# The first convolution of an audio tower's front end: shared frames as float32r value and remainder, both taps in one product

## The diff under test

The third tap's input frame of tile t is the first tap's input frame of tile t+1 (stride 2). A group of a layer with three taps now uses such a shared frame as the stationary side once, with the weights of both taps side by side (256 columns), so that one product adds to two neighbouring tiles; the weights' order in memory becomes tap 2, tap 0, tap 1. In layers 2, 3 and 4 this is a float32 product. In layer 1 the shared frames are also kept as a float32r value (`x0_high`, written by a second GELU on ScalarE from the same PSUM data, 3 of the 8 frames of a batch) and a remainder (`x0_low`, a subtraction on VectorE), the weight pair likewise (`pair_w`), and the product becomes three float32r products of 256 columns: high x high, high x low, low x high. A layer 0 batch now waits for the second GELU of the batch before it. The buffers lie where the expert block's weights are prepared later; the load of these weights waits until the loop's groups are done.

```diff
@@ sync engine
+            sp.wait_ge(conv_done, BEFORE_TAIL)
             for pair, src in (((wg_a, wg_b), gate), ((wu_a, wu_b), up)):
@@ tensor engine: batch_multiply, multiply
                 pe.wait_ge(terms_copied, m + 1)
-                wait(pe, act0_done, m)
+                wait(pe, high0_done, m)
...
+                def product(t, wide, frame, block, first=False, final=False):
+                    return nc.tensor.matmul(prod[g.bank][:, P * t:P * (t + wide)], src[:, P * frame:P * frame + P],
+                                            cw[:, base + block:base + block + wide, :].rearrange("p k c -> p (k c)"),
+                                            start=first, stop=final, skip_group_check=True)
+
+                def split_pair(t, high, low, final):
+
+                    o = prod[g.bank][:, P * t:P * (t + 2)]
+                    w = pair_w[:, g.layer - 1]
+                    nc.tensor.matmul(o, high, w[:, 0, :], start=False, stop=False, skip_group_check=True)
+                    nc.tensor.matmul(o, high, w[:, 1, :], start=False, stop=False, skip_group_check=True)
+                    return nc.tensor.matmul(o, low, w[:, 0, :], start=False, stop=final, skip_group_check=True)
...
-                    for k in range(taps):
-                        at = (first + k) % g.wrap if g.wrap else first + k
-                        last = nc.tensor.matmul(prod[g.bank][:, P * t:P * t + P], src[:, P * at:P * at + P],
-                                                cw[:, BLOCK0[g.layer] + k, :], start=(k == 0), stop=(k == taps - 1))
+                    at = [(first + k) % g.wrap if g.wrap else first + k for k in range(TAPS[g.layer])]
+                    final = t == g.tiles - 1
...
+                    if t == 0:
+                        product(t, 1, at[0], TAP_BLOCK[0], first=True)
+                    product(t, 1, at[1], TAP_BLOCK[1])
+                    if final:
+                        last = product(t, 1, at[2], TAP_BLOCK[2], final=not split)
+                    elif g.layer == 1:
+                        b, k = at[2] // BATCH_T, at[2] % BATCH_T // 2
+                        split.append((t, x0_high[:, b, k, :], x0_low[:, b, k, :]))
+                    else:
+                        product(t, 2, at[2], TAP_BLOCK[2])
+                if g.layer == 1:
+                    pe.wait_ge(pair_low, 1)
+                    pe.wait_ge(low0_done, g.batch)
+                for k, (t, high, low) in enumerate(split):
+                    last = split_pair(t, high, low, k == len(split) - 1)
                 last.then_inc(conv_done, 1)
@@ scalar engine: gelu0, and once before the loop
+                nc.scalar.activation(x0_high[:, b % 5, :, :], c0_ps[:, 0, 0:SPLIT1 * P].rearrange("p (k l) -> p k l", l=P), ACT.Gelu,
+                                     bias=col[:, 8:9], scale=col[:, 0:1]).then_inc(high0_done, 1)
...
+            nc.scalar.activation(pair_w[:, 0, 0, :], cw[:, 0:2, :].rearrange("p k c -> p (k c)"), ACT.Copy).then_inc(pair_high, 1)
@@ vector engine: ahead of a slot's other work, for the batch of two slots ago; and pair_rest(0), low_frames(0, 0) once
+            def low_frames(b, m):
+
+                dve.wait_ge(high0_done, m + 1)
+                t0 = BATCH_T * (b % 5)
+                whole = early[:, t0 * P:(t0 + BATCH_T) * P].rearrange("p (k two l) -> p two k l", two=2, l=P)[:, 0, 0:SPLIT1, :]
+                nc.vector.tensor_tensor(x0_low[:, b % 5, :, :], whole, x0_high[:, b % 5, :, :], ALU.subtract).then_inc(low0_done, 1)
```

More of the change, by code:

```diff
@@ L52 @@
 BLOCKS, EARLY_BLOCKS = 16, 6
+TAP_BLOCK = [1, 2, 0]
+SPLIT1 = 3
 EPS = 1e-5
@@ L363, in audio_tower @@
         gu_rest = [wg_b_r[:, :], wu_b_r[:, :]]
+        pair_w = wg_a_r[:, 0:4 * P].rearrange("p (l part w) -> p l part w", part=2, w=2 * P)
+        x0_high, x0_low = (b[:, 0:5 * SPLIT1 * P].rearrange("p (b k l) -> p b k l", k=SPLIT1, l=P) for b in (wg_b_r, wu_a_r))
         rest_high = x2_r[:, 0:2 * HC * P].rearrange("p (k w) -> p k w", k=2)
@@ L389, in audio_tower @@
         cmean_step, cw_ready = sem("cmean_step"), sem("cw_ready")
+        pair_high, pair_low = sem("pair_high"), sem("pair_low")
+        high0_done, low0_done = sem("high0_done"), sem("low0_done")
         staged, stage_turned, stage_copied, gram_x = (
@@ L546, in multiply @@
                     pe.wait_ge(norm_done, g.bank_free + 1)
-                src, taps = acts[g.layer - 1], TAPS[g.layer]
+                src, base = acts[g.layer - 1], BLOCK0[g.layer]
+                def product(t, wide, frame, block, first=False, final=False):
[8 more added lines that the diff above has]
+                    return nc.tensor.matmul(o, low, w[:, 0, :], start=False, stop=final, skip_group_check=True)
+                split = []
                 for t, first in enumerate(g.inputs):
@@ L550, in multiply @@
                         batch_turn(*between)
-                    for k in range(taps):
-                        at = (first + k) % g.wrap if g.wrap else first + k
-                        last = nc.tensor.matmul(prod[g.bank][:, P * t:P * t + P], src[:, P * at:P * at + P],
-                                                cw[:, BLOCK0[g.layer] + k, :], start=(k == 0), stop=(k == taps - 1))
+                    at = [(first + k) % g.wrap if g.wrap else first + k for k in range(TAPS[g.layer])]
+                    final = t == g.tiles - 1
+                    if TAPS[g.layer] == 2:
+                        product(t, 1, at[0], 0, first=t == 0)
+                        last = product(t, 1, at[1], 1, final=final)
+                        continue
+                    if t == 0:
[13 more added lines that the diff above has]
+                    last = split_pair(t, high, low, k == len(split) - 1)
                 last.then_inc(conv_done, 1)
@@ L876, in _ @@
             last.then_inc(cw_ready, 1)
+            act.wait_ge(cw_ready, 1)
+            nc.scalar.activation(pair_w[:, 0, 0, :], cw[:, 0:2, :].rearrange("p k c -> p (k c)"), ACT.Copy).then_inc(pair_high, 1)
             act.wait_ge(col_in, 16)
@@ L1149, in norm_group @@
                                         rstd[:, g.par, 0:t].unsqueeze(2).to_broadcast([P, t, P]), ALU.mult).then_inc(norm_done, 1)
-            def step(i, s, last):
+            def low_frames(b, m):
[3 more added lines that the diff above has]
+                nc.vector.tensor_tensor(x0_low[:, b % 5, :, :], whole, x0_high[:, b % 5, :, :], ALU.subtract).then_inc(low0_done, 1)
+            def step(i, s, last):
+                z = (s - 2) % NS
+                if z in BATCH:
+                    made = i if z < s else i - 1
+                    if not (isinstance(made, int) and made < 0):
+                        low_frames(BATCH[z], 5 * made + BATCH[z])
                 if not last and s in CH_GRAM:
@@ L1215, in _, with pair_rest @@
             split_chunk(0, 0, None, first=CHUNK // 2)
+            def pair_rest(l):
+                dve.wait_ge(pair_high, l + 1)
+                nc.vector.tensor_tensor(pair_w[:, l, 1, :], cw[:, 3 * l:3 * l + 2, :].rearrange("p k c -> p (k c)"),
+                                        pair_w[:, l, 0, :], ALU.subtract).then_inc(pair_low, 1)
+            pair_rest(0)
+            low_frames(0, 0)
             for s in range(NS):
@@ L1487, in layout @@
         "x": a["x"],
-        "conv_w": np.concatenate([a[f"L0_tok_conv_w{k}"].transpose(1, 2, 0) for k in range(1, 7)], axis=1),
+        "conv_w": np.concatenate([a[f"L0_tok_conv_w{k}"].transpose(1, 2, 0)[:, [2, 0, 1] if TAPS[k] == 3 else [0, 1]]
+                                  for k in range(1, 7)], axis=1),
         "w0_rows": rows, "pick_term": pick, "shift": shift,
```

## What the kernel has to compute

```python
CONVS = [(128, 10, 5)] + [(128, 3, 2)] * 4 + [(128, 2, 2)] * 2   # (channels, taps, stride)
h = x[:, None, :]
for w, g, b, s in zip(conv_ws, ln_gs, ln_bs, strides):
    h = conv_general_dilated(h, w, (s,), 'VALID')     # over time
    h = fp32_layernorm(h over channels, g, b)
    h = gelu(h)
h = fp32_layernorm(h) @ proj_w + proj_b
h = h + attention(layernorm(h))
h = h + experts(layernorm(h))
```

## Where the time went without the edit

| | |
|---|---|
| median of 3 runs | 588.76 us (588.25 to 588.78) |
| profiled execution | 587.23 us, span 585.4 us |
| granted TensorE clock, mean | 0.991 |
| TensorE busy, share of the span | 552.3 us, 94% |
| VectorE / ScalarE / GpSimd busy | 56% / 44% / 44% |
| TensorE busy between 37 and 292 us (the loop after its first slots) | 253.37 of 255.00 us |

### Profiler output for the unedited kernel

One profiled execution on the slowest core, in us unless ns is written; L12 is line 12 of the kernel. 1 busy time (PEld: TensorE's weight loads), 2 busy tenths in 40 slices (PEclk: granted clock), 3 DMA queues, 4 the chain that ended last, 5 costly groups with the idle time before them and its releaser, 6 DMA issues. The chain is left out here.

```text
span 585.4 us, 12373 instructions
## 1 busy us (share of the span) xinstructions
PE 552.3 (94%) x4532; PEld 510.8 (87%) x4532; DVE 326.6 (56%) x734; ACT 256.9 (44%) x377; POOL 255.1 (44%) x312
## 2 busy tenths in 40 slices
PE   4899999999999999999999999784999999999997
PEld 3688999999999999999999999683578889999997
DVE  3567656575756565656434345357389755234344
ACT  1454645555454646555544445373265443111111
POOL 4573747465666565666343344329824400000000
PEclk9999999999999999999999999997899999999999
DMA  6730000000000000000000000040000020000001
GB/s 174 256 141 2 2 0 0 0 0 0 0 0 0 0 0 0 0 0 0 1 1 2 1 2 2 1 149 1 0 2 2 1 82 2 1 1 1 0 1 40
DMA packets 6056, 12.70 MB, mean 22 GB/s; under 512 B 1296, under 2 KB 4863, under 8 KB 5384
## 3 DMA queue, kind: packets, MB, share of 16 engines
q1 hardware_dynamic: 6024, 12.25, 6.4%
HBM read 11.07 MB, written 1.18 MB: 21 GB/s over the span
## 5 line engine op out<-in xcount | busy, mean ns | idle before, releaser
L553 PE MATMUL ps<-shared,early 128*128 128x128 f32 x1272 | 159.2, 277 | 2.0 <-ACT early L841 2.0
L553 PEld LDWEIGHTS ps<-shared,early 128*128 128x128 f32 x1272 | 149.9, 192 | 5.1 <-ACT early L841 2.7
L834 ACT ACTIVATE sq<-ps 128x512 f32<-128x512 f32 (+3 forms) x107 | 59.9, 560 | 163.0 <-PE ps L553 163.0
L553 PE MATMUL ps<-shared,x 128*128 128x128 f32 x1038 | 130.0, 278 | 0.6 <-ACT x L841 0.6
L553 PEld LDWEIGHTS ps<-shared,x 128*128 128x128 f32 x1038 | 121.2, 192 | 5.2 <-issue 4.3
L1003 POOL TENSOR_TENSOR rstd<-vare,neg_half 128x4 f32<-128x4 f32 (+3 forms) x107 | 102.7, 960 | 9.7 <-POOL vare L1000 2.6
L1140 DVE TENSOR_REDUCE var<-sq 128x4 f32<-128x512 f32 (+3 forms) x107 | 67.9, 635 | 55.2 <-ACT sq L834 55.1
L1000 POOL TENSOR_TENSOR vare<-var,eps 128x4 f32<-128x4 f32 (+3 forms) x107 | 21.3, 199 | 152.9 <-DVE var L1140 152.9
L995 POOL TENSOR_TENSOR rstd<-vare,neg_half 128x10 f32<-128x10 f32 x40 | 78.2, 1957 | 9.9 <-DVE vare L1104 7.4
L1147 DVE TENSOR_TENSOR yn<-ps,rstd 128x512 f32<-128x512 f32 (+3 forms) x107 | 68.4, 639 | 19.0 <-POOL rstd L1003 17.4
L841 ACT ACTIVATE x<-ps,col 128x512 f32<-128x512 f32 (+3 forms) x96 | 71.2, 742 | 7.1 <-PE ps L562 7.0
(11 more groups left out here) (175 smaller groups left out, 708.0 us busy)
## 6 DMA issues: line engine op xcount, KB each, us to landing
shared<-in_down SPq DMA_DIRECT2D x1, 2112.0 KB, 9.8
wg_a<-in_gate SPq DMA_DIRECT2D x1, 1152.0 KB, 8.1
wg_b<-in_gate SPq DMA_DIRECT2D x1, 1152.0 KB, 10.4
wu_a<-in_up SPq DMA_DIRECT2D x1, 1152.0 KB, 12.7
wu_b<-in_up SPq DMA_DIRECT2D x1, 1152.0 KB, 16.5
shared<-in_x SPq DMA_DIRECT2D x2, 450.0 KB, 6.4
shared<-in_conv_w SPq DMA_DIRECT2D x1, 640.0 KB, 8.1
moved<-x SPq DMA_DIRECT2D x1, 576.0 KB, 4.2
```

Of the source, the lines that this page charges most:

```text
L553: last = nc.tensor.matmul(prod[g.bank][:, P * t:P * t + P], src[:, P * at:P * at + P], cw[:, BLOCK0[g.layer] + k, :], start=(k == 0), stop ...
L834: nc.scalar.activation(sq[:, g.par, 0:g.tiles * P], prod[g.bank][:, 0:g.tiles * P], ACT.Square, scale=P ** -0.5).then_inc(sq_done, 1)
```

## Timing with the edit

Run time went down by 1.6%.

The changed kernel takes 578.32 us (median of 4 runs, 577.62 to 580.53) against 588.57 us before (4 runs, one more than in the table above): ratio 0.9835, 95% interval 0.982 to 0.985, so 10.25 us less. In a second session it took 579.09 us (6 runs, 576.18 to 580.54) against 588.08 us: ratio 0.9841, 0.9817 to 0.9865.

What follows compares the result with a forecast made beforehand. The prediction took TensorE to bound the loop and summed 588.8 - 13.0 (float32r products) - 1.8 (wide float32) + 2 (switching) + 3 (bank) + 1 (set-up) = 580.0 us, range 576 to 585.

Steps and rivals of the forecast that it cites:

- Bound by TensorE's stream: In the loop, between 37 and 292 us, TensorE is busy 253.37 of 255.00 us, so shortening its stream shortens the run.
- The float32r products, 13.0 us less: Layer 1: three 256-column products at 120 ns replace 447 ns per shared frame, 87 ns less; 50 groups of three, 13.0 us.
- the 2 us for switching between float32 and float32r: On TensorE's path in layer 1 groups: changing number type costs perhaps 40 ns per group, 2 us added.
- Sharing the frame in float32 elsewhere, 1.8 us: Layers 2 to 4: some 120 wide float32 products save about 15 ns each through fewer weight loads, 1.8 us less.
- ScalarE's second GELU holds the layer 0 bank, 3 us: After the two-tile slot: estimated 0.67 us GELU turns 0.54 us slack into about 0.3 us wait per iteration, 3 us added.
- elsewhere the batches lie over 3 us apart: Layer 0 batches away from the two-tile slot: over 3 us apart, so the bank wait was counted only once an iteration.
- 1 us for the set-up at the start: At the start: setting up the weight pair and the first remainder costs about 1 us.
- VectorE's subtraction in that engine's idle share (38%): In the loop: the subtraction fits in VectorE's idle 38%, with no time added for it.
- The slower outcome that was named: Layer 1: 256-column float32r product takes some 173 ns, weight load on path; 10.8 us lost, about 604 us; slower given 0.07.

## Looking back

### Why the prediction was right, and which of its terms were not

The prediction said 580.0 us from 588.8; measured were 578.3 and, in a second session, 579.1. The main cause of the gain is that layer 1's shared frames are multiplied in float32r, with fewer passes of TensorE, and not that they are shared: with these frames multiplied side by side in float32 the kernel took 584.5 us, and with all the helper work done in both kernels, float32r products in place of float32 ones took 578.3 instead of 587.5 us. The total came closer than its terms deserve, since errors on both sides cancelled.

- **Bound by TensorE's stream: right in the loop.** It was busy 94% of the span before and after, and an iteration fell from 28.21 to 26.95 us, 1.26 us in each of the steady iterations: five groups of layer 1 at 0.27 us and about 0.1 us in layer 2, less a wait of 0.18 us. In the first iteration TensorE also waits for other engines, and part of what the products save there goes into longer waits.
- **The float32r products, 13.0 us less: right; the 2 us for switching between float32 and float32r: wrong.** The forecast was 120 ns for a float32r product of 256 columns; 119 ns was measured. One shared frame costs 357 instead of 447 ns. A group went from 2.68 to 2.41 us, exactly 3 x 90 ns, which leaves nothing for the switching. With all helper work kept and the products in wide float32 the kernel took 587.5 us, so the float32r products are worth 8.4 to 9.2 us by the medians. A steady iteration shows it more cleanly: 28.07 against 26.95 us, 75 ns a frame, or 11.2 us in 150 frames, of which 1.3 us is lost again in a longer wait for the remainder at the entry into the loop. The Trainium skill says, in "FP8 and Floating Point Precision", section "TensorE Precision Notes", that true float32 makes four passes through the array. The trace agrees: a float32 product of 128 columns takes 223 ns, 4.1 times the 55 ns of a bfloat16 product of as many columns (four start within 0.22 us, 199.46 to 199.68, in the kernel before), while a float32r product of 256 columns takes 119 ns, 1.1 times the time of two such bfloat16 products. Whether float32r products of 128 columns, without sharing, would gain as much was not run.

```profile
199.46 0.39 PE L527 MATMUL ps<-id_b,terms 128*128 128x128 bf16 x4
199.68 0.55 PE L553 MATMUL ps<-shared,x 128*128 128x128 f32 x3
```

- **Sharing the frame in float32 elsewhere, 1.8 us: right in size, not by the figure it named.** The prediction took 157 ns for a float32 instruction of 192 columns, 3.77 us for 24. The single starts lie 162 to 163 ns apart; the 157 comes out because the float32r product that ends the count starts early. By 157 ns a 256-column product would take 419 ns and save 28 ns, by 162.5 it takes 433 and saves 14, close to the 15 forecast and the 15 measured (0.045 us for the three of a group). In the tail (the last layers, to the projection) the time from the last layer 0 batch to the projection fell from 98.74 to 97.63 us, of which 0.27 us is the last layer 1 group, leaving 0.84 us. Layer 2 gives about 0.1 us an iteration. With layer 1 shared in float32 too and no float32r at all, the kernel took 584.5 us, 3.7 us less than before.
- **ScalarE's second GELU holds the layer 0 bank, 3 us: right place, over-sized.** The wait is 0.18 us an iteration, not 0.3; the prediction's own figures, 0.67 us of GELU less 0.54 us of slack, give 0.13. It held that elsewhere the batches lie over 3 us apart. In the first iteration two of them lie 1.78 us apart (27.71 and 29.49 us before), and there the wait grew by 0.56 us (1.06 to 1.62). That makes about 2.2 us in all. With the bank released after the first GELU the distance at the two-tile slot and the wait of the first iteration were back to their values before, and the loop was 1.9 us shorter.
- **1 us for the set-up at the start: under-sized, since a queue was missed.** The forecast looked for VectorE's subtraction in that engine's idle share (38%). Its queue is in order, though, and once, ahead of the loop, 3.7 us of weight means stand before a remainder that TensorE waits for: 2.33 us, against 1.04 us lost at that place before. With the means moved into the last iteration this place took 6.50 instead of 9.05 us. Besides, TensorE's first convolution product came 1.39 us later (20.82 against 19.43 us), after products at half pace; a kernel with the same instructions up to there had it at 19.47 us, and the cause stays open.
- **The clock was no term at all.** Two of the five traces of kernels that keep one or both of the new long waits of the changed kernel (1.62 and 2.33 us) show the granted clock falling behind one of them, to a mean of 0.60 or 0.70 over 3 to 4 us, for 1.5 to 1.6 us of lost time. In the loop, the traces of the kernels without these waits show none; theirs are 1.25 us or less. Long waits are not needed for it, though: in three other places, among the tail's last groups with waits of 0.5 to 1.0 us one after another, the clock fell too, and cost 1.6 us each time (in the changed kernel's second trace, with the bank released early, and with both waits removed), while the kernel before and the changed kernel's first trace have the same waits at a clock of 1.00.

The misses lie on both sides: 2 us of switching that did not come and about 1 us too much for the bank stand against the queue on VectorE, the late start and the clock. The side work done and unused cost 3.0 us (584.5 to 587.5), of the 4 us forecast for the bank and the set-up. With the bank released early and the means late, the kernel took 572.87 us, 5.4 to 6.2 us below the changed kernel; 4.45 us of it lie in the stretch from the first convolution product to the last layer 0 batch, where the two waits were.

The slower outcome that was named (a 256-column float32r product as dear as a 384-column one, 173 ns) did not occur: such a product took 119 ns, its weight load included.

### What to carry to other kernels

When TensorE is the bound and works in float32, count passes: three float32r products of 256 columns replaced two float32 products of 128 columns on the same frame, eight passes if a float32 product makes four, and were worth more than twice what sharing the stationary frame gave. Whether it holds below 256 columns was not measured here. Price the helper work by place, not by an engine's idle share: walk each in-order queue to the operation that TensorE will wait for, also at the one-time work between a first iteration written out by itself and the loop, and give a PSUM bank back with the first reader if a second one can read the copy in SBUF. A wait on a busy TensorE may cost more than itself: where the granted clock fell behind one, another 1.5 to 1.6 us went, in some executions and not in others. So compare a stretch or a steady iteration beside the median.

### What the runs showed of the hardware

- Going from float32 to float32r products and back on one PSUM bank has no visible cost: 12 x 112 + 9 x 119 ns is the whole 2.41 us of a group.
- The granted clock fell to the lower level (1.2 GHz) for part of the time after TensorE had idled 1.62 us in one execution (0.60 over 30 to 34 us) and 2.32 us in another (0.73 and 0.70 over 50 to 56 us), but not in other executions with the same waits (1.00 over 51 to 57 us in the changed kernel's first trace). It also fell after a row of waits of 0.5 to 1.0 us (0.57 over 372 to 376 us in the changed kernel's second trace, 1.00 over the same products in its first).
- At the start the profile gives a granted clock of 1.00, yet TensorE works at half pace: the same six identity products took 2.93 us (from 18.10 us on, changed kernel) or 1.60 us (from 17.94 us on, with the late weight means), and that moved the first convolution product by about 1.3 us.
